# The loop over expert tiles written out, and two kinds of loads given to other engines

**Trace summary.** The page is one execution under the profiler, slowest core; times in us unless marked ns, Lnnn a source line. Parts: engine busy times, 40 slices in busy tenths (PEclk is TensorE's granted clock), DMA queues, the critical chain, the costliest instruction groups (busy, mean ns, idle before and its releaser), DMA issues. The chain is left out here.

```text
span 1028.2 us, 16224 instructions
## 1 busy us (share of the span) xinstructions
PE 904.8 (88%) x5073; PEld 501.2 (49%) x5074; DVE 539.7 (52%) x965; ACT 332.6 (32%) x563; POOL 216.8 (21%) x207
## 2 busy tenths in 40 slices
PE   0888687999999999699979997999989989999994
PEld 0755433444444444356535555544446656656652
DVE  3599687577477665631258887523323323333331
ACT  0332222234435443432203334211123334433332
POOL 1222043300000000000045551066002212222221
PEclk9999998999999999899989997899989999999998
DMA  8512032335656561490021112744566775444433
GB/s 289 152 31 62 29 93 62 135 119 170 213 173 205 174 205 71 147 315 1 0 86 39 42 41 77 303 164 177 182 214 164 215 195 86 78 81 78 79 60 40
DMA packets 76680, 129.74 MB, mean 126 GB/s; under 512 B 8472, under 2 KB 33048, under 8 KB 76640
## 3 DMA queue, kind: packets, MB, share of 16 engines
q1 hardware_dynamic: 65296, 97.18, 29.1%
q0 software_dynamic: 8176, 18.65, 10.0%
q10 hardware_dynamic: 3168, 13.37, 3.6%
HBM read 74.06 MB, written 55.12 MB: 126 GB/s over the span
## 5 line engine op out<-in xcount | busy, mean ns | idle before, releaser
L674 PE MATMUL bank<-xT_hi,wq 128*128 (+1 forms) x384 | 145.8, 380 | 7.7 <-DVE xT_lo L1393 5.1
L674 PE MATMUL bank<-xT_lo,wq 128*128 (+1 forms) x384 | 145.7, 379 | 0.0
L581 POOL DMA_INDIRECT out<-xn,xg x39 | 61.0, 1563 | 245.2 <-ACT xn L1199 177.9
L935 PE MATMUL bank<-experts,xgT_hi 128*128 x312 | 97.1, 318 | 11.7 <-issue 9.8
L936 PE MATMUL bank<-experts,xgT_hi 128*128 x312 | 96.9, 317 | 0.0
L695 PE MATMUL bank<-wq,fT_hi 128*128 128x512 f16 x192 | 74.6, 389 | 18.9 <-DVE fT_lo L1406 13.6
L1718 DVE SCALAR_TENSOR_TENSOR th<-bank,tg 128x352 f32<-128x352 f32 x39 | 20.4, 524 | 132.1 <-ACT tg L1185 132.1
L695 PE MATMUL bank<-wq,fT_lo 128*128 128x512 f16 x192 | 74.5, 388 | 0.0
L477 POOL TENSOR_SCALAR vareps<-meanvar 128x2 f32<-128x2 f32 (+1 forms) x16 | 6.1, 380 | 307.5 <-DVE meanvar L1328 236.4
L953 PE MATMUL bank<-experts,thT_hi 128*128 x234 | 69.6, 379 | 1.4 <-DVE thT_lo L1726 1.4
L674 PEld LDWEIGHTS bank<-xT_hi,wq 128*128 128x128 f16 x384 | 37.7, 98 | 53.7 <-DVE xT_lo L1393 3.9
(11 more groups left out here) (237 smaller groups left out, 1843.3 us busy)
## 6 DMA issues: line engine op xcount, KB each, us to landing
split_w<-unit_split SPq DMA_DIRECT2D x32, 544.0 KB, 3.1
experts<-split_w ACTq DMA_DIRECT2D x6, 2176.0 KB, 10.5
unit_f<-in_L_ffn_w SPq DMA_DIRECT2D x32, 352.0 KB, 3.7
sorted_x<-pad_row SPq DMA_DIRECT2D x3, 3341.0 KB, 25.8
xg<-sorted_x SPq DMA_DIRECT2D x39, 257.0 KB, 2.7
experts<-split_w SPq DMA_DIRECT2D x2, 2176.0 KB, 19.4
x_res<-in_x SPq DMA_DIRECT2D x8, 512.0 KB, 10.5
ctx_nat<-in_ctx SPq DMA_DIRECT2D x8, 512.0 KB, 11.3
```

The costliest lines, as they stand in the source:

```text
L581: pool.indirect_dma_start(out, bass.IndirectOffsetOnAxis(xg[:, i % XR, ID], 0), ty[:, i % YR, :], None, compute_op=ALU.add,).then_inc(t_y_ ...
L674: last = pe.matmul(bank[at][:], wq[:, c, (t * KC + k) * P:(t * KC + k + 1) * P], part[:, k, bass.ds(g * GW, GW)], start=(k == 0 and part i ...
L935: pe.matmul(bank[1][:, 0:HID], part[:, k, :], experts[:, EXPERTS - 1 - expert, at:at + HID], start=first, stop=end)
```

**Old kernel.**

| | before |
|---|---|
| median of 3 runs | 1036.18 us (1035.35 to 1036.31) |
| profiled execution: its own time | 1029.94 us |
| profiled execution: span of the core | 1028.2 us |
| TensorE matmul busy | 904.8 us (88%) |
| VectorE busy | 539.7 us (52%) |
| ScalarE busy | 332.6 us (32%) |
| GpSimd busy | 216.8 us (21%) |
| HBM traffic, mean over the span | 126 GB/s |
| chain that ended last: TensorE, issue, VectorE, ScalarE | 39%, 4%, 3%, 1% |

**Computes.**

```python
x = x + L0_xattn(layernorm(x), ctx, mask)
x = x + L0_ffn(layernorm(x), ...)                 # weights rounded to float8
x = x + L1_xattn(layernorm(x), ctx, ctx, ...)
x = x + L1_ffn(layernorm(x), ...)

def L1_ffn(h, gate_w, w1, w2, sw1, sw2, sw3):     # h: 2048 x 512
    scores = softmax(h @ gate_w.T)                # 8 experts
    topk_w, topk_idx = top_k(scores, 2)
    topk_w = topk_w / (topk_w.sum(-1) + 1e-20)
    cw = zeros((T, 8)).at[arange(T)[:, None], topk_idx].add(topk_w)
    for e in range(8):
        g, u = split(h @ w1[e])
        moe += cw[:, e, None] * (silu(g) * u @ w2[e])
    return moe + (silu(h @ sw1.T) * (h @ sw2.T)) @ sw3.T
```

**Patch.** TensorE's loop over laps of 12 tiles, with the remaining tiles behind it, becomes one written-out sequence of 38 tiles. In it, the expert of the next tile is read right after the transposes, and the expert of the tile before is kept; both are read anew only once, ahead of tile 1. ScalarE's loop is written out as well. SyncE loads all eight experts and counts them in `experts_loaded`; from the third on, it has two loads under way: it issues the load of expert e and then waits for expert e-1. ScalarE fetches the rows of tiles 6 to 38: the fetch of tile i+2 stands behind `tile_y(i-1)`. The experts' loads count on semaphores of earlier stages.

```diff
@@ sync @@
+            def load_expert(e):
+                sp.dma_start(experts[:, EXPERTS - 1 - e, :].rearrange("p (k u) -> p k u", k=KC),
+                             split_w[e].rearrange("k p u -> p k u")).then_inc(expert_loaded[e], 16)
+            def count_expert(e):
+                sp.wait_ge(expert_loaded[e], expert_done[e])
+                sp.sem_inc(experts_loaded, 16)
...
             for i in range(XR):
-                load_tile(i)
+                sp.dma_start(xg[:, i], sorted_x[i * P:(i + 1) * P, :]).then_inc(x_loaded[i], 16)
+            for e in range(2):
+                count_expert(e)
             ov = out[0:TOK, :].rearrange("(t p) d -> p t d", p=P)
             for m in range(GROUPS):
                 sp.wait_ge(d_acc, done(d_acc, m * GT + GT - 1))
                 sp.dma_start(ov[:, m * GT:(m + 1) * GT, :], x_res[:, m * GT:(m + 1) * GT, :]).then_inc(out_stored, 16)
-            for i in range(XR, SLOTS):
-                load_tile(i)
+            load_expert(2)
+            for e in range(3, EXPERTS):
+                load_expert(e)
+                count_expert(e - 1)
+            count_expert(EXPERTS - 1)
@@ tensor @@
             pe.wait_ge(d_acc, done(d_acc, TILES - 1))
-            with pe.Fori(0, SLOTS // LAP) as lap:
-                last_expert = expert_of(lap * LAP)
-                expert = loaded_expert(lap * LAP + 1)
-                for s in range(LAP):
-                    i = lap * LAP + (s + 1)
-                    tile_up(i, expert)
-                    tile_transpose(i + 1, (s + 2) % XR, lap * (LAP // XR) + (s + 2) // XR)
-                    if s < LAP - 1:
-                        next_expert = loaded_expert(i + 1)
-                    tile_down(i - 1, last_expert)
-                    tile_hidden(i)
-                    last_expert, expert = expert, next_expert
-            rest = SLOTS // LAP * LAP
-            last_expert = expert_of(rest)
-            for i in range(rest + 1, SLOTS):
-                expert = loaded_expert(i)
+            last_expert, expert = expert_of(0), loaded_expert(1)
+            for i in range(1, SLOTS):
                 tile_up(i, expert)
                 if i + 1 < SLOTS:
                     tile_transpose(i + 1, (i + 1) % XR, (i + 1) // XR)
+                    next_expert = loaded_expert(i + 1)
                 tile_down(i - 1, last_expert)
                 tile_hidden(i)
-                last_expert = expert
+                last_expert, expert = expert, next_expert
             tile_down(SLOTS - 1, last_expert)
@@ scalar @@
-            def load_expert(e):
-                act.wait_ge(experts_loaded, 16 * e)
-                act.dma_start(experts[:, EXPERTS - 1 - e, :].rearrange("p (k u) -> p k u", k=KC),
-                              split_w[e].rearrange("k p u -> p k u")).then_inc(experts_loaded, 16)
+            def load_tile(i):
+                act.wait_ge(t_y_left, done(t_y_left, i - XR))
+                act.dma_start(xg[:, i % XR], sorted_x[i * P:(i + 1) * P, :]).then_inc(x_loaded[i % XR], 16)
...
-            for e in range(3, EXPERTS):
-                load_expert(e)
-                lap_tiles(e - 3, (e - 3) % 2)
...
+            for i in range(1, SLOTS):
                 tile_silu(i)
                 if i + 1 < SLOTS:
                     tile_x_hi(i + 1)
                 tile_part_hi(i)
-                tile_y(i - 1, (i - 1) % YR, (i - 1) % XR)
+                tile_y(i - 1)
+                if XR <= i - YR - 1 + XR < SLOTS:
+                    load_tile(i - YR - 1 + XR)
                 tile_h_hi(i)
```

More of the change, by code:

```diff
@@ L226, in build_decoder_pair @@
         sorted_x = nc.dram_tensor("sorted_x", (SLOTS * P, ROW), U32).ap()
+        ring_loaded = [sem(f"ring_loaded{i}") for i in range(RAW)]
+        scales_loaded = sem("scales_loaded")
         ident_zero, ident_ready = sem("ident_zero"), sem("ident_ready")
@@ L273, in build_decoder_pair @@
         d_y_ps, d_acc = sem("d_y_ps", 2 * GT), sem("d_acc", GT)
-        experts_loaded = sem("experts_loaded", 32)
+        experts_loaded = sem("experts_loaded")
+        expert_loaded = loads[0:2] + u_loaded + ring_loaded + [scales_loaded]
+        expert_done = [48, 48] + [16 * (3 * EXPERTS * KC // 2 + 1)] * 2 + [48 * (FC // RAW) + 16] * RAW + [64]
         row_hi, row_lo, row_stored = sem("row_hi"), sem("row_lo", 1), sem("row_stored", 16)
@@ L282, in build_decoder_pair @@
         t_y, t_ycopy = sem("t_y"), sem("t_ycopy", 1)
-        ring_loaded = [sem(f"ring_loaded{i}") for i in range(RAW)]
-        scales_loaded = sem("scales_loaded")
         w_step = sem("w_step")
@@ L437, in _ @@
                 sp.wait_ge(u_stored[i], 16 * (EXPERTS * KC // 2 + 1))
-            for e in range(2):
[L439 to L446, removed]
+            def load_expert(e):
[4 more added lines that the diff above has]
+                sp.sem_inc(experts_loaded, 16)
+            for e in range(2):
+                load_expert(e)
             sp.wait_ge(d_scattered, 16 * TOP_K * TILES)
             for i in range(XR):
-                load_tile(i)
+                sp.dma_start(xg[:, i], sorted_x[i * P:(i + 1) * P, :]).then_inc(x_loaded[i], 16)
+            for e in range(2):
+                count_expert(e)
             ov = out[0:TOK, :].rearrange("(t p) d -> p t d", p=P)
@@ L965, in _ @@
             pe.wait_ge(d_tile_expert, 1)
-            for e in range(2):
-                pe.wait_ge(loads[e], 48)
             pe.wait_ge(filled, 4)
@@ L1194, in tile_h_hi, with tile_y @@
                 act.activation(thT_hi[:].rearrange("p k c -> p (k c)"), bank[3][:, 0:3 * P], ACT.Copy).then_inc(t_hhi, 1)
-            def tile_y(i, slot, x_slot):
+            def load_tile(i):
+                act.wait_ge(t_y_left, done(t_y_left, i - XR))
+                act.dma_start(xg[:, i % XR], sorted_x[i * P:(i + 1) * P, :]).then_inc(x_loaded[i % XR], 16)
+            def tile_y(i):
                 act.wait_ge(t_y, i + 1)
                 act.wait_ge(t_y_left, room(t_y_left, i))
-                act.activation(ty[:, slot, :], bank[4][:], ACT.Copy,
-                               scale=xg[:, x_slot, WEIGHT].bitcast(F32)).then_inc(t_ycopy, 1)
+                act.activation(ty[:, i % YR, :], bank[4][:], ACT.Copy,
+                               scale=xg[:, i % XR, WEIGHT].bitcast(F32)).then_inc(t_ycopy, 1)
             tile_x_hi(0)
             tile_silu(0)
-            act.wait_ge(d_acc, done(d_acc, TILES - 1))
-            act.wait_ge(d_scattered, 16 * TOP_K * TILES)
-            load_expert(2)
             tile_x_hi(1)
@@ L1231, in _ @@
                 tile_part_hi(i)
-                tile_y(i - 1, (i - 1) % YR, (i - 1) % XR)
+                tile_y(i - 1)
+                if XR <= i - YR - 1 + XR < SLOTS:
+                    load_tile(i - YR - 1 + XR)
                 tile_h_hi(i)
-            tile_y(SLOTS - 1, (SLOTS - 1) % YR, (SLOTS - 1) % XR)
+            tile_y(SLOTS - 1)
         @block.vector
```

**Effect.** Run time went down by 0.57%.

| | before | after |
|---|---|---|
| median | 1035.16 us (20 runs, 1030.47 to 1039.1) | 1027.35 us (20 runs, 1024.23 to 1040.98) |
| ratio after to before, 95% interval | | 0.9943 [0.9924, 0.9962] |
| profiled execution: its own time, span | 1029.94, 1028.2 us | 1027.91, 1026.1 us |
| expert tiles: first gate matmul to end of span | 745.3 to 1028.2: 282.9 us | 752.1 to 1026.1: 274.0 us |

The kernel became faster by 0.57%, about 5.9 us. The ratio leaves out the two longest runs of the kernel after (1039.61 and 1040.98 us), which count as a slower state. The two spans differ by 2.1 us only, because the profiled execution after reached its expert tiles 6.8 us later, in stages that the change leaves alone. In the six profiles of this study that start lies anywhere between 745.3 and 752.9 us, so the expert tiles are compared by their own 282.9 and 274.0 us: 8.9 us less.

The account below looks back on a forecast made before the run. TensorE was taken to bind from the first expert tile to the end. 1036.2 us, less 8.7 of issue waits, plus 4 for late row loads, gave about 1031.5 us, with 1026 to 1042 as the range.

Parts of the forecast that it names:

- Issue waits: TensorE waiting on its own instruction stream ahead of a tile's first matmul: 9.8 us in five places, about 8.7 us removed.
- The longer straight code: Written-out tiles in place of laps: costs nothing, since a lap's 12 written-out tiles show no such waits inside.
- Late row fetches while experts stream: ScalarE's row loads beside two expert transfers: one or two, each about 2 to 3 us late, 4 us given back.
- Steady row fetches: ScalarE's fetch behind the scaled copy: 3.3 us for a 2.7 us landing, fits by some 0.3 us, no stall.
- The forecast's slower case: Row fetch 0.4 us late on each of 33 tiles, 13 us: about 1044 us; slower by over 0.2% given 0.23.

**Why the prediction was right.**

The direction was right, and so was the reason for it: time in which TensorE waited for its own instruction stream went away, and later row fetches took part of it back. The forecast was 4.7 us less than 1036.2 us; measured were 5.9 us less by the ratio of the runs (0.9943), 7.8 by the two medians, and 8.9 in the expert tiles of the two profiles. The main cause is TensorE's written-out sequence with the expert read a tile ahead: alone it takes 9.6 parts in a thousand off the time (0.9904, interval 0.9868 to 0.9940), and the moved loads alone take nothing off (1.0016, interval 0.9995 to 1.0037).

- **Issue waits, forecast to fall by 8.7 us: measured 8.3.** They fell from 9.8 us in five places to one of 1.5 us, ahead of tile 1, where two experts are still read right before use; I had kept 1 us of it. With the sequence written out but the experts read late, they were 7.0 us, 1.5 to 1.6 us for each pair of reads. So about 5.5 of the 8.3 us (7.0 less 1.5) are register reads moved to where TensorE has matmuls queued, and 2.8 are the loop: its entry and its jumps, or the addresses that it works out from the lap's register, which no run parts from them.
- **The longer straight code, forecast to cost nothing: right, but a gain was missed.** A steady tile takes 0.075 us less when the sequence is written out (13.09 us for two tiles before, 12.94 with TensorE written out alone), some 2.7 us over 36 tiles. It is there in every written-out kernel and absent in the two with the loop. That the waits compare with constants instead of values worked out in registers is a likely reason, which no run isolates.
- **Late row fetches while experts stream, forecast to cost 4 us: the size came out, by luck.** The forecast was one or two fetches, each 2 to 3 us late. One fetch was late, by 1.43 us of waiting; but the tile's step grew by 3.9 us, from 6.48 to 10.35. TensorE's transposes started 1.6 us late, the next down matmul another 0.8 us late, and the nine down matmuls took 3.36 us instead of 2.05 at a granted clock down to 0.50. The 0.8 us fit the register read of the next tile's expert, which stands between the transposes and the down matmuls and costs 0.78 us where no queued matmul covers it; no run takes it away. Neither this nor the clock was in the forecast. Issued ahead of the tile's silu instead, the fetch was in time, and the expert tiles took 269.9 us instead of 274.0: 4.1 us, the whole cost. With the loop kept, no matmul waited for a fetch, and the moved loads cost about 1.0 us in issue waits at down matmuls: ScalarE's first fetch left 2.4 us later against the experts' loads there, so a couple of us decide whether it is late.
- **Steady row fetches, forecast to fit by 0.3 us: they fit, by more.** The forecast counted 3.3 us of room, from the end of ScalarE's scaled copy, behind which the fetch stands, and took some 0.3 us off for a semaphore's delay, which no row shows by itself. The fetch is issued when that copy starts (both are dated 862.70 us), so it has 3.9 us, not 3.3, for a landing of 2.5 to 3.5 us. The forecast's slower case, in which each of the 33 fetches is 0.4 us late, together 13 us, did not come: no steady tile waits for a fetch.
- **What cancels in the profile.** 8.3 and 2.7 us gained and 3.9 lost make 7.1 of the 8.9 us. Of the other 1.8, TensorE's first expert tile has 1.7: it ran at a granted clock of 0.52 before and 1.00 after. The kernel with TensorE alone written out had 0.53 there, and the same kernel with the experts read late, whose code is the same up to tile 11, had 1.00, so the change does not decide it; in the comparison of these two profiles it is chance. The same 1.7 us explain why that kernel's expert tiles (271.8 us) are only 2.2 us shorter than those of the change. The windows of the first 3 us of that tile, before, after, and with TensorE alone written out (the clock stands behind the five engines):

```profile
745.30:748.30 3.00, 3.00 (x11) 1.67 (x12) 0.00 (x0) 0.00 (x0) 0.00 (x0) 0.52 0.75 275
```
```profile
752.10:755.10 3.00, 3.00 (x21) 2.03 (x22) 0.00 (x0) 0.00 (x0) 0.00 (x0) 1.00 1.01 273
```
```profile
752.90:755.90 3.00, 3.00 (x12) 1.62 (x13) 0.00 (x0) 0.00 (x0) 0.00 (x0) 0.53 0.74 271
```

What stays open: the 20 runs of the change spread over 1024.23 to 1040.98 us, with seven of them above 1032, which is why the ratio gives less than the medians or the profile. That the number of late row fetches differs between executions would fit, since a first tile at the lower clock delays ScalarE's first fetch by 1.7 us against the experts' loads, and so would a clock that falls behind a wait in some of them only; the kernel with the earlier fetch spread over only 1019.26 to 1021.51, but it had four runs, and no profile of a long execution was taken. Whether one expert's transfer at a time would also have spared tile 6 was not tried.

The Trainium skill's page "Runtime: NRT & Kernel Launch", section "Instruction fetch mechanics", says that a taken branch to a target outside the sequencer's window stops it until the target has been fetched, and that this is a reason to unroll. The trace agrees in direction: 1.5 and 0.7 us above the two reads at the two places where the loop jumps back, and 0.8 and 0.7 us there with the loads moved and the loop kept; no run shows the fetch itself. The Trainium skill's page "DMA: Bandwidth & Descriptors", section "Rules for kernel authors", says that issuing from several engines brings no bandwidth, since all share the same DMA engines. The trace agrees: on its own queue, ScalarE's first row fetch took 5.4 us beside the experts' transfers, and 8.4 us where it was issued earlier, against a median of 2.7 us over all.

**What to carry to other kernels.**

A register read that decides an operand's address belongs a step ahead, behind work that is already queued: read right before use it cost 0.8 us each time, and the loop around it another 0.7 to 1.5 us at each of its two jumps. When a load moves to an engine that works in order, look for the earliest instruction of that engine behind which its buffer is free, not the nearest one, and count its room for the worst landing time of the stretch, here 5 to 8 us beside bulk transfers, rather than for the median of 2.7. Judge the parts of a combined change one by one: here, in the profiles of the expert tiles, one part gave 11 us and the other took back about 4, and moving one call kept both the moved loads and the gain.

**What the runs showed of the hardware that was not expected.**

- A DMA issue on ScalarE's queue is not dated behind the end of the activation in front of it: both have 862.70 us, while the activation runs for 0.69 us. The landing counted from that date, 2.5 us at the least and 2.7 in the median, is that of the same fetch from SyncE's queue before.
- A wait of 1.43 us on TensorE cost 3.9 us, since the next matmuls started another 0.8 us late and the granted clock then fell to 0.50 (1.2 GHz). The length of a wait alone did not decide that. A wait of 3.06 us at a lap's entry before was not followed by such a fall: that step was 9.64 us long, 3.09 more than its neighbours. At the next lap's entry, a wait of 2.25 us before left the clock at 1.00, and one of 2.23 us with the loads moved alone was followed by 0.50 and a step of 10.42 us instead of 8.83.
- TensorE's steady tile is some 0.07 us shorter in written-out code than in the loop, though no wait row of the loop shows that time.
